# Wider token rows in a mixture-of-experts block: the gate travels with the token, on a ring of seven tiles

### What is the reference?

```python
x = L0_attn_x                                   # [4, 512, 128] f32
mod = (silu(c) @ wmod).reshape(4, 6, 1, 128)
sa, ca, ga, sb, cb, gb = (mod[:, i] for i in range(6))
ga = (2 * (ga >= 0) - 1) * maximum(abs(ga), 0.25)
gb = (2 * (gb >= 0) - 1) * maximum(abs(gb), 0.25)
h = layernorm(x) * (1 + ca) + sa
x = x + ga * attention(h)    # 16 heads of 8; 0.5+0.5*tanh(15*(q.k-0.27)), gated by sigmoids, times v
h = layernorm(x) * (1 + cb) + sb
logits = h @ Ws + bs                            # 8 experts, top 2, softmax of the two
g, u = einsum('td,edf->tef', h, Wg), einsum('td,edf->tef', h, Wu)     # F = 344
y = einsum('tef,efd->ted', silu(g) * u, Wd)
x = x + gb * einsum('ted,te->td', y, combine)
```

### What was edited?

The row is 2 * 128 + 4 words wide, and its last 128 carry the batch's gate `mod[:, b, 5]`, written on GpSimd. VectorE multiplies a slot's result with them as it takes it from PSUM, and the multiplication with the gate at the end is gone. The ring `xg` has 7 places instead of 15, in the same tile. `sg` and `hid` lie in `tanh`, so the memset of `hid` is gone. The gate's arithmetic (`mod_gates(1)`) comes in the first batch. The last batch's turning, logits and rank come one or two slots earlier on VectorE, the logits and rank one slot earlier on TensorE, and its eight row stores come before scatter 4 instead of scatter 6.

```diff
@@ -50,10 +50,10 @@
-    ROW = D + 4
+    ROW = 2 * D + 4
     UNUSED = E - 1
 
-    XRING = 15
+    XRING = 7
     YRING = 13
@@ -63,10 +63,10 @@
-    TURN_W_STEPS = (0, 13, 12, 8)
+    TURN_W_STEPS = (0, 13, 11, 8)
...
-    LAST_CENTER, LAST_NORM, LAST_TURN, LAST_LOGIT, LAST_RANK = 0, 1, 3, 5, 7
+    LAST_CENTER, LAST_NORM, LAST_TURN, LAST_LOGIT, LAST_RANK = 0, 1, 2, 3, 5
@@ -85,8 +85,8 @@
-        sg = sb("sg", [P, 2, F])
-        hid = sb("hid", [P, 2, FC * P])
+        sg = tanh[:, 0].rearrange("p a t -> p (a t)")[:, 0:2 * F].rearrange("p (a f) -> p a f", a=2)
+        hid = tanh[:, 1].rearrange("p a t -> p (a t)")[:, 0:2 * FC * P].rearrange("p (a f) -> p a f", a=2)
@@ -545,6 +545,10 @@
             def second_rows(b):
                 pool.wait_ge(h2_ready, b + 1)
+                if b == 0:
+                    pool.wait_ge(mod_ready, 2)
+                g.tensor_copy(h2x[:, b % 2, :, :, D + 4:ROW],
+                              mod[:, b, 5].unsqueeze(1).unsqueeze(1).to_broadcast([P, TOP, TT, D]))
                 link(g.tensor_copy(h2x[:, b % 2, 1, :, 0:D], h2s[b % 2]))
@@ -566,7 +570,6 @@
             gated(0)
-            g.memset(hid[:], 0.0)
             g.memset(h2x[:], 0.0)
@@ -610,10 +613,10 @@
             gated(3)
-            weights(11)
             store_rows(0, (1,))
             residual(2)
             store_rows(1, range(TOP))
+            weights(11)
@@ -1129,6 +1132,7 @@
             mod_gates(0, fT[:].rearrange("p (b d) -> p b d", d=D), h2T[:])
+            mod_gates(1, fT[:].rearrange("p (b d) -> p b d", d=D), h2T[:])
             prep_qkv(1, 1)
@@ -1224,7 +1228,6 @@
             weights(n + 3)
-            mod_gates(1, gqe[:], gv[:])
             fuse(B - 1)
@@ -1270,14 +1273,14 @@
-                    v.tensor_copy(yv[:, m % YRING], R[:, y_bank(m), 0:D]).then_inc(y_ready, 1)
+                    v.tensor_tensor(yv[:, m % YRING], R[:, y_bank(m), 0:D], xg[:, m % XRING, D + 4:ROW],
+                                    ALU.mult).then_inc(y_ready, 1)
                 last_post(j)
 
             for b in range(B):
...
                 link(v.tensor_tensor(y, y, y12[1][:, TT * b:TT * (b + 1)], ALU.add))
-                link(v.tensor_tensor(y, y, mod[:, b, 5].unsqueeze(1).to_broadcast([P, TT, D]), ALU.mult))
                 v.tensor_tensor(x1[:, b], y, x1[:, b], ALU.add).then_inc(yo_ready[b], 1)
@@ -1525,11 +1528,11 @@
-                if j == LAST_TURN - 1:
+                if j == LAST_TURN:
                     post(B - 1, 1)
-                if j == LAST_LOGIT - 1:
+                if j == LAST_LOGIT:
                     post(B - 1, 2)
-                if j == LAST_RANK - 1:
+                if j == LAST_RANK:
                     rank(B - 1)
```

### What did one profiled run look like?

One profiled execution on the slowest core, in us unless ns is written; L12 is line 12 of the kernel. 1 busy time (PEld: TensorE's weight loads), 2 busy tenths in 40 slices (PEclk: granted clock), 3 DMA queues, 4 the chain that ended last, 5 costly groups with the idle time before them and its releaser, 6 DMA issues.

```text
span 314.8 us, 6196 instructions
## 1 busy us (share of the span) xinstructions
PE 272.5 (87%) x1803; PEld 165.6 (53%) x1803; DVE 199.3 (63%) x666; ACT 188.1 (60%) x309; POOL 137.1 (44%) x179
## 2 busy tenths in 40 slices
PE   3699899999999999999991999989799899999700
PEld 1364444334544245443430422279699899999600
DVE  7859766986688896875472256184595445555336
ACT  2262587998778996789981488734245455555200
POOL 6210922661246344641487207523277744444600
PEclk9979799999999999999998799999799999999955
DMA  4300063011101101000111101123022332200173
GB/s 117 102 1 0 2 159 92 1 46 47 45 11 36 26 23 57 2 22 26 40 45 43 45 1 54 36 66 82 27 77 90 106 92 80 68 35 27 42 264 144
DMA packets 19927, 17.93 MB, mean 57 GB/s; under 512 B 4232, under 2 KB 16584, under 8 KB 19896
## 3 DMA queue, kind: packets, MB, share of 16 engines
q1 hardware_dynamic: 15656, 11.75, 13.5%
q0 software_dynamic: 2272, 4.72, 4.2%
q10 hardware_dynamic: 1968, 1.07, 1.1%
HBM read 10.75 MB, written 6.78 MB: 56 GB/s over the span
## 4 chain that ended last, share of the span: by engine, by line
PE 58%; DVE 13%; issue 10%; POOL 7%; ACT 5%; DMA 3%; SPq 2%; POOLq 0%; DVEq 0%; ACTq 0%
PE AV L1366 13%; PE S L1353 8%; PE R L1504 6%; ACT tanh L721 4%; POOL xrows L558 4%; PE R L1315 4%; PE R L1301 3%; PE AV L1491 2%; PE S L1472 2%; PE AV L1432 2%; PE R L1336 2%; PE R L1491 2%; PE S L1477 2%; PE S L1476 2%; PE S L1473 2%
## 5 line engine op out<-in xcount | busy, mean ns | idle before, releaser
L721 ACT ACTIVATE tanh<-S 128x1024 f32<-128x1024 f32 x128 | 123.5, 1027 | 32.9 <-PE S L1353 32.2
L1366 PE MATMUL AV<-tanh,gvz 128*32 128x512 f32 x512 | 69.2, 612 | 0.0
L632 POOL DMA_INDIRECT yrows<-proj,qkT x39 | 37.3, 958 | 38.7 <-DVE proj L1273 35.2
L1353 PE MATMUL S<-QA,KA 32*128 32x512 f32 x256 | 51.4, 498 | 3.0 <-ACT tanh L721 2.5
L748 ACT ACTIVATE sg<-S 128x344 f32<-128x344 f32 x39 | 17.8, 457 | 45.6 <-PE S L1477 45.6
L1264 DVE SCALAR_TENSOR_TENSOR hid<-sg,qkT,S 128x344 f32<-128x344 f32 x39 | 22.3, 572 | 32.9 <-ACT sg L748 32.7
L558 POOL DMA_INDIRECT xrows<-h2x,addr x32 | 31.3, 978 | 22.7 <-DVE h2x L1028 13.4
L1504 PE MATMUL R<-wd,hidT 128*128 (+1 forms) x234 | 33.3, 279 | 0.0
L1353 PEld LDWEIGHTS S<-QA,KA 32*128 32x128 f32 x256 | 21.5, 185 | 17.9 <-ACT tanh L721 11.3
L485 POOL TENSOR_TENSOR rstd<-ve,mhalf 128x4 f32<-128x4 f32 x12 | 12.5, 1044 | 40.0 <-DVE ve L820 39.9
L1504 PEld LDWEIGHTS R<-wd,hidT 128*128 128x128 f32 (+1 forms) x234 | 29.8, 195 | 0.2 <-issue 0.2
(11 more groups left out here) (200 smaller groups left out, 542.2 us busy)
## 6 DMA issues: line engine op xcount, KB each, us to landing
qkT<-xrows SPq DMA_DIRECT2D x39, 66.0 KB, 1.9
wraw<-in_L_ffn_Wg SPq DMA_DIRECT2D x8, 172.0 KB, 2.3
wraw<-in_L_ffn_Wu SPq DMA_DIRECT2D x8, 172.0 KB, 2.3
xin<-in_L_attn_x SPq DMA_DIRECT2D x4, 256.0 KB, 3.2
wd<-in_L_ffn_Wd SPq DMA_DIRECT2D x8, 128.0 KB
room<-yrows SPq DMA_DIRECT2D x4, 256.0 KB, 4.4
gvz<-yrows ACTq DMA_DIRECT2D x4, 256.0 KB, 4.9
out_x<-xin SPq DMA_DIRECT2D x4, 256.0 KB, 2.0
```

What stands on the lines that cost most here:

```text
L632: pool.indirect_dma_start(yrows, bass.IndirectOffsetOnAxis(ap=xg.bitcast(I32)[:, j % XRING, D:D + 1], axis=0), yv[:, j % YRING], None).the ...
L721: a.activation(tanh[:, n % 4], S[:, pr], ACT.Tanh, bias=-THRESHOLD * SHARPNESS, scale=SHARPNESS).then_inc(tanh_ready, 1)
L1353: last = mm(S[:, pr, u], KA[r0:r0 + 32, i, kt * P:(kt + 1) * P], QA[r0:r0 + 32, i, :], start=True, stop=True)
L1366: last = mm(AV[32 * lane:32 * lane + 32, :], gvz[:, kt, i, lane], tanh[:, n % 4, lane % 2], start=s == 0, stop=s == STEPS - 1)
```

### How fast was the old version?

| | |
|---|---|
| median of 3 runs | 317.54 us (316.41 to 318.17) |
| the profiled execution | 316.91 us, its span 314.8 us |
| TensorE busy | 272.5 us (87%) |
| VectorE, ScalarE, GpSimd busy | 199.3, 188.1, 137.1 us |
| attention ends (last `fT` written) | from 203.68 us, 0.76 us long |
| down matmuls of two following slots, late stage | 284.09 and 286.14 us |
| first pass of the last four passes of batches | from 304.02 us |

### Faster or slower?

Run time went up by 9.1%.

The changed kernel takes 347.34 us (median of 4 runs, 344.04 to 347.98); the kernel before takes 317.86 us (median of 4). The ratio is 1.0915, 95% interval 1.0826 to 1.1004: 9% slower, or 29.5 us. The profiled execution took 344.04 us, with a span of 342.3 us.

The account below looks back on a forecast made before the run. Attention was taken as set by ScalarE and TensorE, the expert loop by TensorE at 2.05 us a slot and its tile supply. 317.5 + 20 + 2.5 + 1 - 2.7 gave 338 us; predicted 337, range 327 to 345.

Parts of the forecast that it names:

- The main cause: Expert loop: with seven tile buffers instead of fifteen, the load of slot j waits for the scatter of slot j-7.
- result-to-load trip: Last 22 slots: result to scatter to load takes some 6.6 us where the ring gives about 5.6.
- three rounds: Last 22 slots: the ring's shortfall adds 2 to 3 us over three rounds.
- A price read twice: Scatter 4, behind the last batch's eight stores: lands about 3.2 us later, from 0.96 + 2.22 us.
- The two long stops: Expert loop: TensorE lacks tiles at loads 11 and 17; together 20 us later, the first contained in it.
- The first: Load 11, behind scatter 4 and the eight row stores: comes at 241 us, wanted near 231; about 10 us.
- The second: Load 17, behind eight pad stores (9.62 us of issue) that follow load 16: lands near 266 us, before at 245.5.
- Tile 17: First late slot of the expert loop: its load lands near 266 us instead of 245.5, 20 us later.
- The scatter of slot 9: Expert loop: load 16, ahead of the pad stores, waits for this scatter, said to land near 251 us.
- The clock behind the stops: TensorE in the expert loop: slower matmuls behind the stops, 1 us added.
- The end: End of the kernel: one DVE pass of 0.70 us fewer for each of four batches, some 2.7 us gained.
- What was called slack: Extra gate copies on GpSimd and earlier gate arithmetic on VectorE: lie in slack, at most 1 us.

Follow-up runs that it names:

- stores spread: Changed kernel with the eight row stores of batch 3 issued one ahead of each of scatters 4 to 11, instead of all ahead of scatter 4: 339.05 us.
- pads first: Changed kernel with SyncE's eight pad stores issued ahead of load 11 instead of behind load 16: 337.33 us, ratio 1.0613 to the kernel before.

### Why was the prediction wrong?

**The main cause, and what was foreseen.** The prediction was slower, 337 us (327 to 345; its terms add up to 338), and the kernel takes 347.3 us. The cause it named is the one that the runs show: seven places for tiles instead of fifteen. The kernel before with that one number changed takes 350.3 us (ratio 1.096); the changed kernel with fourteen places takes 308.0 us (ratio 0.961). So the ring costs 32 us in the old kernel and, by the medians, 39 us in the changed one. The rest of the change gains 10 us where places are many; with seven places it gains 3 us, which the intervals do not tell from nothing. Of the 29.5 us lost, the traces put 18.4 before the turn of tile 17, where TensorE stands still for 8.94, 2.40 and 6.03 us, and 14.9 us behind it; the attention and the end give some back.

**The step that failed: how often the ring closes.** The prediction reasoned that a result-to-load trip of some 6.6 us had 5.6 us to fit into, and charged the miss in three rounds, one per turn of the ring, for 2 to 3 us. The late slots, from the turn of tile 17 on, took 66.1 us where they had taken 51.2: 14.9 us. Loading tile t takes the result of slot t-7, but TensorE makes that result in its queue right behind the turn of tile t-3. When a turn stops for its tile, the result that frees the place for a tile only three slots on stops with it, so the loss comes again every three slots and not every seven. In the trace one such trip, turn step to turn step, takes 7.46 us (303.56 to 311.02) against 6.15 us for three slots at 2.05 us. Put in the prediction's terms, three slots leave 6.15 - 1.85 = 4.3 us once the turn, the down projection and the copy are taken off (303.56 to 305.41), and not 5.6. A loss of 1.3 us in each of some seven loops of the 22 late slots is 9 to 10 us (an estimate from this one trip). The remaining 5 us are not split further; the trace shows a slot of 3.9 us at the low clock behind tile 17, a load of 3.44 us before the stop at tile 21, and some scatters that landed after 2.8 to 2.9 us. With one place more the loop is four slots (8.2 us), and the late slots fell to 55.6 us and the kernel to 330.1 us. With the down projection put ahead of the turn, ring unchanged, the late slots fell to 59.8 us in its trace, though the whole, 343.0 us, cannot be told from the changed kernel's. So the order in the queue acts on the loop, and not only the count of places.

**A price read twice.** The prediction added 0.96 us of issue and 2.22 us of landing for a scatter. In the trace the 2.22 us count from the start of the issue (305.68 to 307.90). From the end of the copy (305.41) to the next turn step (311.02) the trip is 5.6 us, not 6.6. That error leaned to the slow side and hid nothing: the count of rounds was what mattered.

**The two long stops were there; the second ended earlier than forecast.** The first was put at about 10 us, as scatter 4 stands behind eight stores of GpSimd; it is 8.94 us, and 2.02 us when the stores are issued one at a time. The second was put down to the pads standing behind load 16; it is 6.03 us, and it is gone when the pads are issued earlier. Each of these two runs gave back 8 to 10 us by the medians (339.1 and 337.3 us). Between them stands a third stop that the prediction did not have, 2.40 us at tile 15. Tile 17 was forecast 20 us later; it is 15.2 us later on the clock of the trace, 18.4 us counted from the end of the attention. The scatter of slot 9, which lets load 16 and then the pads go, was put at 251 us and landed at 245.9. So the forecast has two errors that partly cancel: some 5 us too much before tile 17, and some 11 us too little behind it.

**The clock behind the stops was priced low.** The prediction gave it 1 us. Stretches of the changed kernel: busy time and count of TensorE, its weight loads, VectorE, ScalarE and GpSimd, then the granted clock, the DMA share and GB/s.

```profile
235.00:240.00 5.00, 4.46 (x21) 4.43 (x22) 0.58 (x2) 0.99 (x3) 0.96 (x1) 0.55 0.21 57
...
261.00:267.00 6.00, 6.00 (x27) 5.94 (x28) 1.45 (x4) 1.77 (x5) 0.96 (x1) 0.51 0.18 54
```

TensorE had stood still for 8.94 and 6.03 us, and behind each stop it is busy while the granted clock is near the 1.2 GHz level (0.55 and 0.51 of 2.4 GHz). The same comes behind the 2.40 us stop at tile 15 (0.60 from 249 to 253 us). The six down matmuls take 1.28 us at 236.63 and 0.67 us at 240.09. The turns of tiles 11 and 12 are 3.6 us apart (236.21 and 239.81), those of 17 and 18 3.9 us (261.56 and 265.41), those of 15 and 16 again 3.6 us. In the kernel before the same three slots took 2.35, 2.42 and 2.07 us, so the three are 4.2 us longer. None of these slots has a booked wait for a tile. How much of the 4.2 us reaches the end was not tried; on the chain that ended last stand the slow down matmuls at 236.63, 261.98 and 265.83 us (1.28, 1.28 and 1.23 us, where 0.67 is the figure at full clock), which alone are 1.8 us, so 1 us was too little. The Trainium skill, TensorE: Matmul & The Clock Gate, Part 1: The HAM clock gate, says that the array runs at half rate after idling and at the full 2.4 GHz again after sustained work; the trace agrees on both levels.

**The end was right.** One VectorE pass a batch is gone, and the end takes 15.3 us instead of 18.0: 2.7 us, as forecast.

**What was called slack: no loss, and a gain that was mostly given back.** The copies and the new order in the attention were given at most 1 us of loss. From the first batch's last step to the last batch's, the changed order takes 120.6 us (79.9 to 200.5) where the kernel before takes 126.4 us (77.3 to 203.7). But the first batch ends later with it, at 79.9 to 84.4 us in six traces against 77.3 and 78.1 in the two with the old order. So the attention ends at 200.5 to 205.1 us against 203.7 and 205.3, and of the 6 us little is left. Why the first batch takes longer was not tried. In the kernel before GpSimd waits 9.83 us for a weight before it issues the row stores, VectorE then waits 6.0 us for GpSimd, and ScalarE stands still for 8.96 us. Timeline of the kernel before:

```profile
171.47 1.72 DVE L985 SCALAR_TENSOR_TENSOR h2x<-h2x,rstd,mod 128x128 f32<-128x128 f32 x4 [6.00 <-POOL rstd L485]
...
175.12 1.94 ACT L721 ACTIVATE tanh<-S 128x1024 f32<-128x1024 f32 x2 [8.96 <-PE S L1353]
```

In the changed kernel that weight comes behind the stores, and ScalarE's longest wait in the same stretch is 2.4 us:

```profile
178.35 3.77 ACT L724 ACTIVATE tanh<-S 128x1024 f32<-128x1024 f32 x4 [2.39 <-PE S L1356]
```

The 120.7 us came again in the kernels with the new order and 8 or 14 places (83.8 to 204.5, 82.1 to 202.8), and the old order with 7 places took 127.2 us, so the shorter stretch goes with the order. That it is the moved weight was read from the trace and not tried by itself.

**The rows' width.** Twice the bytes lengthen a load from 1.9 to 2.1 us (median from issue to landing, 66 and 130 KB). The Trainium skill, DMA: Bandwidth & Descriptors, Anatomy of one DMA, puts a DMA that GpSimd issues at some 2.0 us whatever its size plus its bytes at 436 GB/s, an estimate of 0.15 us for the difference. These loads are issued by SyncE and not by GpSimd; the trace shows 0.2 us, near that. The ring of 7 in the old kernel with narrow rows needs 64.6 us for the late slots against 66.1 us (one trace each), so width is at most a small part of them.

**What stays open.** How much of the 18.4 us before tile 17 belongs to each stop. The two were taken away one at a time, each with the other still there, and with 7 places; the sum of the two gains need not be the gain of both. They are not independent: with the stores issued one at a time the stop at tile 17 grew from 6.03 to 8.40 us.

### What carries over to other kernels?

Count a ring's slack from the engine queue, not from the number of places: find the last instruction ahead of the freeing one in the same in-order queue that waits for a tile, and take the distance between that tile and the one to be loaded. Here it was three slots, not seven, and a trip 1.3 us too long for three slots came back at every third; one place more took 10.5 us off the late slots and 17 us off the whole. And before a ring shrinks, look at what else shares the queues of the trip: eight stores on GpSimd and eight on SyncE had been harmless with fifteen places, and each became a stop of 6 to 9 us.

### What did the runs show that was not expected?

- The waits that the trace books on TensorE tell only part of a slower pace. From 275 us on they are 0.2 to 0.7 us each in the changed kernel, while a slot takes 2.6 us instead of 2.05 (turns at 293.08 and, seven slots on, 311.38). Stretches of equal work, of the changed kernel and of the kernel before, with TensorE's busy time and count first:

```profile
261.00:327.00 66.00, 58.46 (x390) 52.53 (x391) 24.86 (x70) 26.10 (x70) 22.99 (x25) 0.96 0.23 67
```

```profile
245.00:297.00 52.00, 50.98 (x391) 49.82 (x391) 25.23 (x71) 26.29 (x71) 25.96 (x29) 1.00 0.21 64
```

  For the same matmuls TensorE is booked busy 7.5 us longer; the lower clock after the stop for tile 17 is part of that, and how much of the rest is waiting inside a booked matmul was not measured. The pace of one repeated instruction is the safer reading.
- A scatter's landing is not a constant. It is 2.2 us for most in the chain of the changed kernel, and 2.83 to 2.92 us for some (278.85, 286.88, 313.14); with a store of rows issued just behind it, it was 4.00 and 3.89 us (223.76 and 239.26, stores spread). A loop that is closed through a scatter stretches with it.
- Two of the kernels spread wide from one execution to the next: 334.5 to 343.0 us with the pads first and 334.2 to 344.9 us with the stores spread, where 18 runs of the kernel before lie within 314.2 to 320.2 us. It does not go with the loop alone, as the changed kernel itself lies within 344.0 to 349.0 us. Why was not looked into.
